# Row maxima of |h|: absolute values on ScalarE, a running maximum of 1024 columns on VectorE

### Which function is being tuned?

```python
h = bit_linear(x, w1)             # 1024 -> 4096 channels, ternary weights
h = depthwise_conv1d(h, w, b)     # three taps along the sequence
h = silu(h)
# bit_linear(h, w2) first quantises each row (position) of h:
scale = 127.0 / clip(max(abs(h), axis=-1), 1e-5)    # maximum over 4096 channels
hq = clip(round(h * scale), -128, 127)
y = einsum(hq, w2q) / scale
```

### What was edited?

ScalarE, after each Silu of 128 x 2048 values, waits for it and writes the absolute values into a new buffer `habs` of the same size. VectorE no longer reduces four channel tiles of `h` to 512 columns and folds the result into the running maximum; it keeps a running maximum of 1024 columns and folds the two halves of `habs` into it, one maximum of 1024 columns for each half (for the first step one maximum of the two halves). One more maximum after the last step brings 1024 columns to 512. There is one `habs`, so each Abs waits until VectorE has read the one before. The semaphore `ab` now counts 16 a block.

```diff
+        self.habs = at("habs", 2048, F32, o_w + 4 * K)
...
     def pe_scale2(self, e, b):
         s = self.sem
-        e.wait_ge(s["ab"], 15 * (b + 1))
+        e.wait_ge(s["ab"], 16 * (b + 1))
...
     def act_silu(self, e, b, j):
         s = self.sem
-        e.wait_ge(s["hl"], 8 * b + j + 1)
+        n = 8 * b + j
+        e.wait_ge(s["hl"], n + 1)
         h = self.h2[:, j * 2048:(j + 1) * 2048]
         e.activation(h, h, AF.Silu).then_inc(s["si"], 1)
+        e.wait_ge(s["si"], n + 1)
+        if n:
+            e.wait_ge(s["ab"], self.abs_read(n - 1))
+        e.activation(self.habs[:, :], h, AF.Abs).then_inc(s["sa"], 1)
+
+    def abs_read(self, n):
+        b, j = divmod(n, 8)
+        return 16 * b + (1 if j == 0 else 2 * j + 1)
...
     def dve_absmax(self, e, b, j):
         s = self.sem
-        e.wait_ge(s["si"], 8 * b + j + 1)
-        h = self.h2[:, j * 2048:(j + 1) * 2048].rearrange("p (c t) -> p t c", t=512)
-        k = 15 * b + 2 * j - 1
+        n, a, h = 8 * b + j, self.acc2[:, :], self.habs
+        e.wait_ge(s["sa"], n + 1)
         if j == 0:
             if b:
                 e.wait_ge(s["am_T"], b)
-            e.tensor_reduce(self.acc2[:, 0:512], h, axis=AX, op=ALU.max,
-                            apply_absolute_value=True).then_inc(s["ab"], 1)
-        else:
-            e.wait_ge(s["ab"], k)
-            e.tensor_reduce(self.acc2[:, 512:1024], h, axis=AX, op=ALU.max,
-                            apply_absolute_value=True).then_inc(s["ab"], 1)
-            e.wait_ge(s["ab"], k + 1)
+            e.tensor_max(a, h[:, 0:1024], h[:, 1024:2048]).then_inc(s["ab"], 1)
+            return
+        for i in range(2):
+            e.wait_ge(s["ab"], 16 * b + 2 * j - 1 + i)
+            e.tensor_max(a, a, h[:, i * 1024:(i + 1) * 1024]).then_inc(s["ab"], 1)
+        if j == 7:
+            e.wait_ge(s["ab"], 16 * b + 15)
             e.tensor_max(self.acc2[:, 0:512], self.acc2[:, 0:512], self.acc2[:, 512:1024]).then_inc(s["ab"], 1)
```

More of the change, by code:

```diff
@@ L1226 @@
         bo_in xr_in0 xr_in1 xr_in2 xb o_ps z n1 sc1 sd1 sd2 x1_out0 x1_out1 x1_out2 xqt0 xqt1 w1q_in
-        cwb_in hal_ps hl_pre f1 id cv0 cv hl si ab am_T s2 s2_ps qm q f2 ev n2
+        cwb_in hal_ps hl_pre f1 id cv0 cv hl si sa ab am_T s2 s2_ps qm q f2 ev n2
         w2_in0 w2_in1 w2_in2 y_in0 y_in1 y_in2 y_in3 out0 out1 out2 out3""".split()
```

### What does the profiler show before the change?

How to read it: one execution, slowest core, us unless ns; L and a number is a source line. 1 busy time by engine, 2 the same in 40 slices (tenths; PEclk the granted TensorE clock), 3 DMA queues, 4 the chain that set the end, 5 groups by cost and what they waited for, 6 DMA issues and landing times.

```text
span 2217.3 us, 38207 instructions; the slowest of 8 cores (2206.5 to 2217.3 us)
## 1 busy us (share of the span) xinstructions
PE 1812.9 (82%) x11842; PEld 751.3 (34%) x11842; DVE 1437.1 (65%) x2496; ACT 965.6 (44%) x1705; POOL 616.5 (28%) x366
## 2 busy tenths in 40 slices
PE   4996499999999999999999998545668967867856
PEld 1442133333433433333333433212223423333322
DVE  1356457667666676666666653885778678778672
ACT  0344256666666666666666663002322312312300
POOL 2000006999999989930000001220000000000000
PEclk9998589999999999999999999776869978979978
DMA  9988424655756657633223326443000103103131
GB/s 161 193 236 241 111 54 77 127 119 120 129 107 123 129 104 124 122 68 56 58 45 56 54 28 166 142 142 101 0 0 29 39 10 114 38 1 114 38 104 57
DMA packets 248059, 207.15 MB, mean 93 GB/s; under 512 B 193977, under 2 KB 214458, under 8 KB 247354
## 3 DMA queue, kind: packets, MB, share of 16 engines
q1 hardware_dynamic: 216762, 150.17, 29.2%
q0 software_dynamic: 31104, 54.54, 12.7%
HBM read 143.31 MB, written 52.96 MB: 89 GB/s over the span
## 4 chain that ended last, share of the span: by engine, by line
PE 55%; DVE 18%; issue 9%; DMA 9%; ACT 5%; SPq 2%; another core or an unknown queue 1%; DVEq 0%; ACTq 0%; POOL 0%; POOLq 0%
PE pss L440 8%; PE psc L502 7%; PE pss L974 6%; DMA wst<-w_in 6%; PE pss L456 5%; PE pss L991 5%; PE pss L419 5%; PE psm L508 5%; PE pss L448 3%; DVE acc L1115 3%; PE pss L476 2%; DVE h L1093 2%; PE pss L477 2%; PE psc L991 2%; ACT pt L576 2%
## 5 line engine op out<-in xcount | busy, mean ns | idle before, releaser
L576 ACT ACTIVATE pt<-pss 128x512 bf16<-128x512 f32 x1024 | 559.9, 596 | 336.6 <-PE pss L456 335.7
L659 DVE TENSOR_REDUCE mx<-pss 128x1 f32<-128x512 f32 (+4 forms) x688 | 381.3, 584 | 163.8 <-PE pss L419 102.5
L656 DVE TENSOR_REDUCE mx<-pss 128x1 f32<-128x512 f32 (+4 forms) x576 | 321.5, 583 | 178.7 <-PE pss L424 95.3
L974 PE MATMUL pss<-xqt,w1q 128*128 128x512 bf16 x1024 | 261.1, 413 | 104.7 <-DVE h L1093 104.6
L1041 ACT ACTIVATE h<-pss,cbi,cw 128x512 f32<-128x512 f32 x128 | 98.7, 776 | 418.4 <-PE pss L974 361.5
L440 PE MATMUL pss<-qt,kt 64*128 64x512 bf16 x1024 | 255.3, 386 | 18.3 <-ACT pt L576 12.5
L419 PE MATMUL pss<-kt,qt 64*128 64x512 bf16 x1024 | 239.1, 388 | 32.1 <-DMA cb<-f_d 13.4
L991 PE MATMUL pss<-w2s,xq 128*128 128x512 fp8e4 x768 | 217.2, 393 | 27.9 <-DVE y L1163 13.0
L761 POOL TENSOR_SCALAR wst<-wst 128x1024 f32<-128x1024 f32 x64 | 232.1, 3627 | 10.6 <-POOL wst L759 10.6
L456 PE MATMUL pss<-mrow,sel 64*128 64x512 bf16 (+3 forms) x1392 | 222.1, 325 | 0.0
L508 PE MATMUL psm<-pt,onesb 128*64 128x512 bf16 x1024 | 198.4, 384 | 0.0
(11 more groups left out here) (169 smaller groups left out, 2395.9 us busy)
## 6 DMA issues: line engine op xcount, KB each, us to landing
wst<-w_in SPq DMA_DIRECT2D x64, 512.0 KB, 5.5
wst<-w_in POOLq DMA_DIRECT2D x64, 512.0 KB, 5.4
w2s<-w2q_d SPq DMA_DIRECT2D x32, 512.0 KB, 3.6
f_d<-fbuf SPq DMA_DIRECT2D x64, 192.0 KB, 2.2
cb<-f_d SPq DMA_DIRECT2D x64, 192.0 KB, 5.9
u_d<-pw SPq DMA_DIRECT2D x64, 192.0 KB, 4.7
xr<-x_in SPq DMA_DIRECT2D x16, 512.0 KB, 3.9
x_d<-xr SPq DMA_DIRECT2D x16, 512.0 KB, 2.6
```

The costliest lines, as they stand in the source:

```text
L576: e.activation(self.pt[:, o:o + 512], self.ebank(j), AF.Exp).then_inc(s["e_done"], 1)
L656: r = e.reduce_max(self.mx[:, o + c:o + c + 1], b[:, 0:k], axis=AX)
L659: r = e.reduce_max(self.mx[:, n:n + 1], b[:, k:512], axis=AX)
L974: m = e.matmul(self.f1bank(f), self.w1q[:, kc * DH + hc * 128: kc * DH + hc * 128 + 128], self.xqt[:, kc * S + b * 512: kc * S + b * 512 + ...
```

### How fast was the old version?

| | |
|---|---|
| Time, median of 3 runs (lowest, highest) | 2228.92 us (2220.1, 2256.71) |
| Profiled execution: its own time, its span | 2218.85 us, 2217.3 us |
| Spans of the 8 cores | 2206.5 to 2217.3 us |
| Busy: TensorE, VectorE, ScalarE, GpSimd | 1812.9, 1437.1, 965.6, 616.5 us |
| Share of the span on the chain that ended last: PE, DVE, ACT | 55%, 18%, 5% |

### Did it help?

Change in run time: -0.22%.

| | before | after |
|---|---|---|
| Time, median of 19 runs (lowest, highest) | 2224.66 us (2218.0, 2275.08) | 2217.64 us (2212.32, 2222.46) |
| Ratio to before, 95% interval | | 0.9978 (0.9969 to 0.9987) |
| Busy on the page: DVE, ACT | 1437.1, 965.6 us | 1386.3, 1026.8 us |
| First to last Silu, median of 8 cores | 545.1 us | 540.2 us |

The account below looks back on a forecast made before the run. One serial loop through VectorE's row maximum was taken to pace block 0 and the later quantising steps, TensorE the others. Gains of 6 and 4.4 us, less 0.15 us four times, made 10 us: 2217 us, from 2199 to 2233.

Parts of the forecast that it names:

- The maxima wait for Abs, and 0.5 us of a step's 1.9 us of saved work is left.: VectorE-paced steps, six in block 0, two in each later block: VectorE waits 1.3 us more; 12 x 0.5 = 6 us gained.
- The first tile of a block, with one maximum instead of two, gains 1.1 us, four times.: First tile's row maximum on VectorE: single maximum gains 1.1 us, 4 times, 4.4 us.
- The end of a block loses about 0.15 us.: Tile 7: Silu, Abs and maxima run in series because of the one Abs buffer; about 0.15 us lost, 4 times.
- Two steps in each later block gain alike.: Quantising steps of blocks 1 to 3: two in each block gain 0.5 us a step, as in block 0.
- Steps that TensorE bounds give nothing.: Other steps of blocks 1 to 3: fourth group waits behind a convolution that waited for TensorE itself; no gain.
- Abs may need another function table than Silu.: ScalarE, some 20 loop steps: two 1.28 us loads each, about 40 us later, 2265 us; slower by over 2%: 0.06.

### Why was the prediction right, and where its gain was twice too large?

The main cause of the outcome: the change takes about 60 us of work off VectorE, part of it in steps where VectorE sets the pace, but puts an Abs of 1.91 us behind Silu on ScalarE, and the maxima have to wait for it, 57.3 us in all. (In each step ScalarE's fourth eviction of a PSUM bank is followed by Silu, and on VectorE by convolution and then the row maximum; times of a step are counted from the start of that eviction.) With Abs left out and the same maxima taken from h directly, the kernel takes 2170.8 us, ratio 0.9767; with Abs it takes 2217.6 us, ratio 0.9978. So 47 of some 52 us of possible gain are lost through Abs, in part because TensorE's clock stays lower with it (below); no run holds the clock fixed, so the share of each is an account from the steps and not a measurement. With Abs in two halves, so that the first maximum starts earlier, and with more ScalarE time in all, it takes 2198.5 us. With Abs added to the kernel before and read by nobody, the ratio is 1.0003 (0.9976 to 1.0029). So it is the wait that costs and hardly the work: of the 47 us at most some 6 could be ScalarE's added work by that interval, and the traces show 2.7 up to the last transposes.

Point by point:

- **The predicted time was 2217 us, with a range of 2199 to 2233 and a gain of 0.5%, about 10 us.** The time was 2217.64 us. But the kernel before took 2224.66 us in these runs and not 2228.92, and by the ratio the gain was 4.9 us (2.9 to 6.9). That the time itself came within 0.6 us is luck: the starting value was 4.3 us too high, and the way down from it, 11.9 us where the medians lie 7.0 apart, was 4.9 us too long. The terms themselves add up to 9.8 us. The mechanism held; its sum was twice too large.
- **The maxima wait for Abs, and 0.5 us of a step's 1.9 us of saved work is left.** Right in kind. It was foretold that VectorE would wait for Silu and Abs in series. Abs ran 1.91 us for an assumed 1.90, a maximum 1.225 us for an assumed 1.21. By the Trainium skill (VectorE: DVE Perf Modes, The TRN2 errata) an fp32 `tensor_tensor` add of N columns takes (N + 151)/0.96 ns, which gives an estimate of 1224 ns for 1024 columns; the maximum agrees with it in the trace, with 1225 ns. What the prediction left out were the handovers: 0.14 us from the end of Silu to the start of Abs (1611.56 to 1611.70) and 0.17 us from the end of Abs to the maximum (1613.61 to 1613.78). The row maximum ended 7.28 us after the fourth eviction of the step where 7.07 was forecast, against 7.6 before, so 0.3 us a step was left and not 0.5.
- **The first tile of a block, with one maximum instead of two, gains 1.1 us, four times.** (A tile is here what one Silu covers, 128 x 2048 values.) Too large. After the fourth eviction its maximum ended 0.44 us sooner in block 0 and 0.85 to 0.89 us sooner in the later blocks, 3.1 us in all for a forecast of 4.4.
- **The end of a block loses about 0.15 us.** This was the term most mis-sized, relative to its size. Before each block's transposes of the maxima TensorE idles 0.96, 0.61, 0.95 and 0.65 us longer than before the change, 3.2 us in all, where 0.6 was forecast: Silu, Abs, the wait for the one buffer, two maxima and one more maximum stand in series there, and each handover that the prediction left out counts. The stretch also holds the row maximum of tile 6, which ends some 0.3 us sooner than before, so the loss at the end itself is larger still. In block 0 Abs of tile 7 starts at 1642.08, 1.30 us after Silu has finished, behind the maxima of tile 6. PE's timeline of the kernel before and of the kernel after, end of block 0:

```profile
1637.00 1.09 PE L1004 MATMUL psm<-identf,acc 128*128 128x128 f32 x4 [12.55 <-DVE acc L1118]
```

```profile
1647.76 1.09 PE L1005 MATMUL psm<-identf,acc 128*128 128x128 f32 x4 [13.51 <-DVE acc L1130]
```

- **Two steps in each later block gain alike.** This was missed: in blocks 2 and 3 the function table is changed for a Sqrt and back, and the load back, 1.28 us, falls into the third step and comes between the fourth eviction and Silu. There Abs pushes the maxima out to 2.94 us of waiting, and the row maximum ends 8.7 us after the eviction, where before it ended after 8.55 us (1857.03 - 1848.48): a loss. ScalarE and VectorE in the kernel before:

```profile
1848.48 0.78 ACT L1041 ACTIVATE h<-pss,cbi,cw 128x512 f32<-128x512 f32 x1 [9.80 <-PE pss L974]
```

```profile
1857.03 1.22 DVE L1149 TENSOR_TENSOR h<-h,psm 128x1024 f32<-128x1024 f32 x1
```

ScalarE's timeline of the kernel after, and VectorE's, whose next operation starts at 1863.41:

```profile
1854.71 0.78 ACT L1042 ACTIVATE h<-pss,cbi,cw 128x512 f32<-128x512 f32 x1 [9.12 <-PE pss L975]
1855.51 1.28 ACT L1051 ACT_TABLE_LOAD   x1
1856.80 1.91 ACT L1051 ACTIVATE h<-h 128x2048 f32<-128x2048 f32 x1
1858.86 1.91 ACT L1055 ACTIVATE habs<-h 128x2048 f32<-128x2048 f32 x1
```

```profile
1860.94 2.55 DVE L1127 TENSOR_TENSOR acc<-acc,habs 128x1024 f32<-128x1024 f32 x2 [2.94 <-ACT habs L1055]
```

- **Steps that TensorE bounds give nothing.** Right: in the second half of blocks 1 to 3, Silu follows Silu by 14.83 us before and after, and also with Abs left out altogether. TensorE's idle time of 0.86 us before its fourth group there is ended by the convolution, which had itself waited for TensorE, and not by the row maximum.
- **Abs may need another function table than Silu.** This was the prediction's way to a slower kernel. It does not: three table loads stand before Silu and none before Abs, as before. The Trainium skill (ScalarE: Activation LUTs, Table sets: the hidden batching unit) says that abs is among the cheap functions that every set holds; the trace agrees, with no load between Silu and Abs in 32 tiles.
- **Not in the sum at all: TensorE's clock.** The steps of block 0 changed by more than VectorE's waits and work alone. From Silu of tile 0 to Silu of tile 6, median of 8 cores, the kernel before takes 77.9 us, the changed one 74.2, with Abs in halves 68.3, without Abs 57.4. Without Abs a step loses 1.9 us of VectorE's time against before (7.6 to 5.7 us from eviction to the end of the maxima), but 3.4 us of its length. In the changed kernel the same six steps shrank by 3.7 us, where the earlier end of the row maximum gives 2.1.

Put together, the waits give 3.1 us for the first tiles, some 2.8 for the other steps (five in block 0, as the sixth lies in the stretch at its end, two in block 1, one each in blocks 2 and 3 less the one that lost) and -3.2 at the ends of the blocks, 2.7 in all; the clock in block 0 adds about 1.6. That makes 4.3 of the 4.9 to 5.5 us measured. The prediction's terms for the waits were too large by some 7 us, and a term that it did not have gave back part of that.

### What carries over to other kernels?

Before work is moved to an engine with spare time, follow the one value through: where the taker stands between the producer and a consumer that sets the pace, its time counts in full, less the slack that was there before, however idle that engine is on the page. Here Abs and two handovers less the slack come to 1.91 + 0.14 + 0.17 - 0.65 = 1.57 us, and VectorE waited 1.59. ScalarE's busy share of 44% said nothing here; the 0.65 us of slack between the end of Silu and the start of the reduction said more. If such a move is wanted, hand over in pieces (two halves gained 19 us here), and add every handover to the sum, 0.14 to 0.17 us each here, above all where a block ends and all of it is in series.

### What did the runs show of the hardware?

The granted clock of TensorE in the steps of block 0 rose as VectorE's part of the loop shrank. The stretches are of block 0, of the kernel before, the changed one, Abs in halves, and Abs left out (us, busy time of PE, PEld, DVE, ACT, POOL, PEclk, DMA share, GB/s):

```profile
1574.00:1626.00 52.00, 34.73 (x120) 12.88 (x120) 38.63 (x43) 18.33 (x21) 0.00 (x0) 0.80 0.00 0
```

```profile
1583.00:1634.00 51.00, 35.55 (x132) 13.58 (x130) 31.89 (x44) 26.40 (x24) 0.00 (x0) 0.87 0.00 0
```

```profile
1573.00:1616.00 43.00, 29.91 (x130) 12.20 (x128) 31.90 (x44) 26.76 (x28) 0.00 (x0) 0.98 0.00 1
```

```profile
1551.00:1601.00 50.00, 36.70 (x163) 15.21 (x164) 40.42 (x57) 24.05 (x25) 0.00 (x0) 1.00 0.00 0
```

TensorE's pause before the fourth group is 3.77 us, 3.43, 2.58 and 1.85 in the steps read of these four, and the clock 0.80, 0.87, 0.98 and 1.00 of 2.4 GHz. At the lower level, 1.2 GHz, the fourth group of eight matmuls takes up to 3.57 us, at the upper, 2.4 GHz, 1.89 us, and the loop waits for it. One group of the kernel before and one with Abs left out:

```profile
1620.88 3.57 PE L974 MATMUL pss<-xqt,w1q 128*128 128x512 bf16 x8 [3.77 <-DVE h L1093]
```

```profile
1600.42 1.89 PE L975 MATMUL pss<-xqt,w1q 128*128 128x512 bf16 x8 [1.85 <-DVE h L1101]
```

In the changed kernel the steps are mixed, some with the short group and some with the long one, in TensorE's timeline (two groups to a line; the first and the third line, with the pause of 3.4 us, begin with the fourth group):

```profile
1594.07 3.61 PE L975 MATMUL pss<-xqt,w1q 128*128 128x512 bf16 x16 [3.44 <-DVE h L1105]
1598.48 3.61 PE L975 MATMUL pss<-xqt,w1q 128*128 128x512 bf16 x16 [0.81 <-DVE h L1105]
1605.53 5.30 PE L975 MATMUL pss<-xqt,w1q 128*128 128x512 bf16 x16 [3.43 <-DVE h L1105]
```

So time saved on VectorE was paid back twice in block 0: once as itself, and once in a faster TensorE. That the shorter pause is what raised the clock is read from four kernels in which both went together; no run changed the one alone. The other surprise is the old reduction: with its inputs 512 columns apart it takes 3.66 us for 2048 columns, 1.79 ns a column, where two maxima of 1024 contiguous columns take 2.45 us in all. A reduction of 1024 contiguous columns elsewhere in the same kernel (L910, 128x1 from 128x1024) takes 1.22 us, 1.19 ns a column, so it is not reduction as such that is slow; whether the distance of the inputs or their number, four for each output, makes the difference, no run shows.
